# A graph-attention layer on one core: half of the adjacency cast and transposed by DMA instead of transposed by TensorE

### Which function is being tuned?

```python
mean = jnp.mean(H, axis=0); var = jnp.var(H, axis=0)
Hn = (H - mean) * jax.lax.rsqrt(var + BN_EPS) * gamma + beta
Hx = Hn @ Wt + bt
e = jax.nn.sigmoid(Hx @ Hx.T)
mask = jnp.ceil(A * 0.01) > 0
Am = jnp.where(mask, e, NEG_FILL)
Am = Am.at[idx, idx].set(1.0)
Aw = jax.nn.softmax(Am, axis=1)
out1 = _leaky_relu(Hn @ W1 + b1)
out2 = _leaky_relu(Aw @ (Hn @ W2 + b2))
# result: layernorm(x + concatenate([out1, out2], axis=-1)), x = H of 8192 x 128, A = adj of 8192 x 8192, float32
```

### What does the change do?

adj[I, J] no longer goes through SyncE's ring. GpSimd's queue loads it with a cast to bfloat16 into one of four buffers (`adj_c`), and SyncE's queue transposes it from SBUF to SBUF into one of two buffers (`adj_d`), in four calls of 128 x 512 for each visit. VectorE's mask reads `adj_d` in SBUF in place of the PSUM tile. TensorE's `transpose_adj` and its PSUM bank are gone. The steps of GpSimd's work on finished row groups are cut in three and put between its loads. adj[J, I] is loaded as before.

```diff
-        ring = sb("ring", [P, RING, 2, GB, GW], F32)
+        ring_j = sb("ring_j", [P, RING, GB, GW], F32)
+        adj_c = sb("adj_c", [P, CAST, GB, HW], BF16)
+        adj_d = sb("adj_d", [P, TURN, HB, GB, P], BF16)
...
+    HB = 4
+    HW = HB * P
+    CAST, TURN = 4, 2
+    CASTS, TURNS = 1, GB
...
+            def turn(v):
+                sp.wait_ge(adj_cast[v % CAST], 16 * CASTS * (v // CAST + 1))
+                if VISITS[v][0] == VISITS[v][1]:
+                    sp.wait_ge(diag_set, GB * (VISITS[v][0] + 1))
+                if v >= TURN:
+                    sp.wait_ge(masked_i, UT * (v - TURN) + UT)
+                for b in range(GB):
+                    sp.dma_start(adj_d[:, v % TURN, :, b, :], adj_c[:, v % CAST, b, :], transpose=True
+                                 ).then_inc(adj_turned[v % TURN], 16)
+
             for v, (gi, gj) in enumerate(VISITS):
                 s = v % RING
-                if v >= RING:
-                    sp.wait_ge(adjt_ready, UT * (v - RING) + UT)
-                sp.dma_start(ring[:, s, 0, :, :], adj_rows[:, gi * GB:(gi + 1) * GB, gj * GW:(gj + 1) * GW]
-                             ).then_inc(adj_loaded[s][0], 16)
...
+                if gi != gj:
+                    if v >= RING and OFF[UT * (v - RING + 1)]:
+                        sp.wait_ge(masked_j, OFF[UT * (v - RING + 1)])
+                    sp.dma_start(ring_j[:, s, :, :], adj_rows[:, gj * GB:(gj + 1) * GB, gi * GW:(gi + 1) * GW]
+                                 ).then_inc(adj_j_loaded[s], 16)
+                if v:
+                    turn(v - 1)
+            turn(NV - 1)
...
+            def cast(v):
+                gi, gj = VISITS[v]
+                if v >= CAST:
+                    w = v - CAST
+                    pool.wait_ge(adj_turned[w % TURN], 16 * TURNS * (w // TURN + 1))
+                pool.dma_start(adj_c[:, v % CAST, :, :], adj_rows[:, gi * GB:(gi + 1) * GB, gj * GW:(gj + 1) * GW]
+                               ).then_inc(adj_cast[v % CAST], 16)
...
+            for v in range(CAST):
+                cast(v)
+            set_diagonal(0)
+            set_diagonal(2)
+            for i in range(4):
+                first_half(i)
+            for v in range(CAST, NV):
+                cast(v)
+                if v < ROW1 and v % 2 == 0:
+                    set_diagonal(v)
...
+                for i in range(ON_POOL):
+                    if v == min(END[i] + 3, NV - 1):
+                        sums_part(i)
+                    if v == min(END[i] + 4, NV - 1):
+                        mean_part(i)
+                    if v == min(END[i] + 5, NV - 1):
+                        norm_part(i)
...
             def mask_i(u):
+                v, t = divmod(u, UT)
                 dve.wait_ge(split_done, u + 1)
-                dve.wait_ge(adjt_ready, u + 1)
                 if u >= 2:
                     dve.wait_ge(prod_i_done, u - 1)
-                stt(out=p_i[:, u % 2, :], in0=adj_t[:, :], scalar=0.0, in1=f_b[:, u % NF, :],
-                    op0=ALU.is_gt, op1=ALU.mult).then_inc(masked_i, 1)
+                if 2 * t == GB - HB:
+                    dve.wait_ge(adj_turned[v % TURN], 16 * TURNS * (v // TURN + 1))
+                h = 2 * t - (GB - HB)
+                stt(out=p_i[:, u % 2, :], in0=adj_d[:, v % TURN, h:h + 2, :, :].rearrange("p h b n -> p (h b n)"),
+                    scalar=0.0, in1=f_b[:, u % NF, :], op0=ALU.is_gt, op1=ALU.mult).then_inc(masked_i, 1)
...
-            def transpose_adj(u):
-                for h in range(2):
-                    for b in range(GB):
-                        m = nc.tensor.transpose(adj_t[:, o:o + P], upper[:, b, c:c + P], ident_bf[:, :])
```

More of the change, by code:

```diff
@@ L45, in gnn_kernel @@
     RING = 3
+    HB = 4
+    HW = HB * P
+    PW = GW - HW
+    CAST, TURN = 4, 2
+    CASTS, TURNS = 1, GB
     NSC, NF = 3, 4
@@ L128, in gnn_kernel @@
         sc = [pb(f"sc{i}", [P, GW], F32) for i in range(NSC)]
-        adj_t = pb("adj_t", [P, UW], BF16)
         pt_ps = [pb(f"pt_ps{i}", [P, GW], F32) for i in range(2)]
@@ L146, in gnn_kernel @@
             sem("out1_made"))
-        adj_loaded = [[sem(f"adj_loaded{s}_{h}") for h in range(2)] for s in range(RING)]
+        adj_j_loaded = [sem(f"adj_j_loaded{s}") for s in range(RING)]
+        adj_cast = [sem(f"adj_cast{s}") for s in range(CAST)]
+        adj_turned = [sem(f"adj_turned{s}") for s in range(TURN)]
         scores_ready, tanh_done, exp_done, split_done = (
             sem("scores_ready"), sem("tanh_done"), sem("exp_done"), sem("split_done"))
-        adjt_ready, masked_i, masked_j, diag_set = sem("adjt_ready"), sem("masked_i"), sem("masked_j"), sem("diag_set")
+        masked_i, masked_j, diag_set = sem("masked_i"), sem("masked_j"), sem("diag_set")
         pt_ready, pt_copied, prod_i_done, prod_j_done = (
@@ L167, in gnn_kernel, with loads_j @@
         LAST_STEPS = 6 + 3 * NLB
-        def loads_of(v, h):
-            return sum(w % RING == v % RING and (h == 0 or is_off(UT * w)) for w in range(v + 1))
+        def loads_j(v):
+            return sum(w % RING == v % RING and is_off(UT * w) for w in range(v + 1))
         flush_no = {}
@@ L239, in set_diagonal @@
             def set_diagonal(v):
-                pool.wait_ge(adj_loaded[v % RING][0], 16 * loads_of(v, 0))
+                pool.wait_ge(adj_cast[v % CAST], 16 * CASTS * (v // CAST + 1))
                 for b in range(GB):
-                    blk = ring[:, v % RING, 0, b, b * P:(b + 1) * P]
+                    blk = adj_c[:, v % CAST, b, b * P:(b + 1) * P]
                     nc.gpsimd.affine_select(out=blk, in_=blk, compare_op=ALU.not_equal, fill=1.0, base=0,
                                             pattern=[[-1, P]], channel_multiplier=1).then_inc(diag_set, 1)
[L247 to L254, removed]
+            def cast(v):
[5 more added lines that the diff above has]
+                               ).then_inc(adj_cast[v % CAST], 16)
             def bc(v, w):
@@ L266, in row_sums, with sums_part @@
                 return n
[L268 to L271, removed]
+            EPI = 6 + 7 + 3 + 7 + 3
+            def sums_part(i):
+                n = EPI * i
+                lower = res[:, i * GB:(i + 1) * GB, DH:D]
                 acc = acc_s[:, i * GB:(i + 1) * GB, :]
@@ L283, in _, with mean_part @@
                 tt(lower, lower, att[:, :, :], ALU.add).then_inc(epi_step, 1)
-                pool.wait_ge(epi_step, n + 6)
-                n = row_sums(rows, cent, n + 6)
+            def mean_part(i):
+                rows = res[:, i * GB:(i + 1) * GB, :]
+                pool.wait_ge(epi_step, EPI * i + 6)
+                n = row_sums(rows, cent, EPI * i + 6)
                 ts(mean[:, :], cent[:, :, 0], 1.0 / D, None, ALU.mult).then_inc(epi_step, 1)
@@ L290, in _, with norm_part @@
                 tt(sq[:, :, :], cent[:, :, :], cent[:, :, :], ALU.mult).then_inc(epi_step, 1)
-                pool.wait_ge(epi_step, n + 3)
-                n = row_sums(sq, sq, n + 3)
+            def norm_part(i):
+                rows = res[:, i * GB:(i + 1) * GB, :]
+                pool.wait_ge(epi_step, EPI * i + 16)
+                n = row_sums(sq, sq, EPI * i + 16)
                 ts(var[:, :], sq[:, :, 0], 1.0 / D, LN_EPS, ALU.mult, ALU.add).then_inc(epi_step, 1)
@@ L297, in _ @@
                 tt(rows, cent[:, :, :], bc(var[:, :], D), ALU.mult).then_inc(epi_step, 1)
-                n += 3
-                pool.wait_ge(epi_step, n)
+                pool.wait_ge(epi_step, n + 3)
                 pool.dma_start(out_rows[:, i * GB:(i + 1) * GB, :], rows).then_inc(stored, 16)
+            END = {i: v for v, (i, j) in enumerate(VISITS) if i != j and j == NG - 1}
+            ROW1 = 2 * NG - 1
+            for v in range(CAST):
[8 more added lines that the diff above has]
+                    set_diagonal(v)
+                    if v // 2 + 2 < NG:
+                        first_half(v // 2 + 2)
+                for i in range(ON_POOL):
[5 more added lines that the diff above has]
+                        norm_part(i)
             pool.wait_ge(last_step, LAST_STEPS - NLB)
@@ L438, in mask_j @@
                 if t == 0:
-                    dve.wait_ge(adj_loaded[v % RING][1], 16 * loads_of(v, 1))
+                    dve.wait_ge(adj_j_loaded[v % RING], 16 * loads_j(v))
                 if o >= 2:
                     dve.wait_ge(pt_ready, 2 * (o - 1))
-                blk = ring[:, v % RING, 1, 2 * t:2 * t + 2, :].rearrange("p b n -> p (b n)")
+                blk = ring_j[:, v % RING, 2 * t:2 * t + 2, :].rearrange("p b n -> p (b n)")
                 stt(out=p_j[:, o % 2, :], in0=blk, scalar=0.0, in1=f_b[:, u % NF, :],
@@ L579, in make_scores @@
                     mm(o[:, :], j_lo, hx[:, hi:hi + GW], start=False, stop=True).then_inc(scores_ready, 1)
-            def transpose_adj(u):
[L582 to L591, removed]
-                for h in range(2):
-                    for b in range(GB):
```

(7 more changed lines are left out.)

### What does the profiler show before the change?

How to read it: one execution, slowest core, us unless ns; L and a number is a source line. 1 busy time by engine, 2 the same in 40 slices (tenths; PEclk the granted TensorE clock), 3 DMA queues, 4 the chain that set the end, 5 groups by cost and what they waited for, 6 DMA issues and landing times.

```text
span 1158.3 us, 42011 instructions
## 1 busy us (share of the span) xinstructions
PE 1119.5 (97%) x18308; PEld 911.0 (79%) x18308; DVE 1055.2 (91%) x1051; ACT 920.5 (79%) x1345; POOL 471.7 (41%) x495
## 2 busy tenths in 40 slices
PE   5989999999999999999999999999999999999993
PEld 4667878777888888888888888888888888888882
DVE  4789999999998999998999899999898999999996
ACT  3668888888888888888888888888888888888881
POOL 1314444446400540071045027045081545485896
PEclk9999999999999999999999999999999999999997
DMA  9037777669888888888888888888888888888851
GB/s 296 2 117 247 247 242 241 224 223 314 274 251 262 252 270 256 256 258 262 259 254 268 254 256 265 259 253 269 253 261 262 261 262 261 262 262 259 267 180 38
DMA packets 147417, 279.74 MB, mean 242 GB/s; under 512 B 5473, under 2 KB 15329, under 8 KB 147233
## 3 DMA queue, kind: packets, MB, share of 16 engines
q1 hardware_dynamic: 145040, 273.43, 77.1%
q0 software_dynamic: 1040, 3.41, 0.8%
q10 hardware_dynamic: 1152, 0.20, 0.1%
HBM read 272.83 MB, written 4.19 MB: 239 GB/s over the span
## 4 chain that ended last, share of the span: by engine, by line
PE 94%; issue 2%; DVE 2%; ACT 0%; POOL 0%; ACTq 0%; DVEq 0%; POOLq 0%
PE pt_ps L629 19%; PE adj_t L596 10%; PE sc L576 10%; PE sc L575 10%; PE sc L579 10%; PE acc_j L603 6%; PE acc_j L604 6%; PE acc_j L602 6%; PE acc_i L603 5%; PE acc_i L604 5%; PE acc_i L602 5%; PE pt_ps L551 1%; PE acc_i L560 1%; PE acc_j L560 0%; DVE f_b L425 0%
## 5 line engine op out<-in xcount | busy, mean ns | idle before, releaser
L425 DVE TENSOR_TENSOR f_b<-f_b 128x1024 f16<-128x1024 f32 x272 | 391.4, 1439 | 0.0
L352 ACT COPY p_t<-pt_ps 128x512 f32<-128x512 f32 x480 | 257.6, 588 | 141.6 <-PE pt_ps L629 141.6
L338 ACT ACTIVATE f_b<-sc 128x512 f32<-128x512 f32 x544 | 325.0, 598 | 36.7 <-PE sc L579 17.8
L432 DVE SCALAR_TENSOR_TENSOR p_i<-adj_t,f_b 128x1024 f32<-128x1024 bf16 x272 | 330.6, 1215 | 11.7 <-DVE f_b L425 8.1
L343 ACT ACTIVATE f_b<-f_b,cols 128x1024 f32<-128x1024 f32 x272 | 313.7, 1153 | 8.9
L443 DVE SCALAR_TENSOR_TENSOR p_j<-ring,f_b 128x1024 f32<-128x1024 f32 x240 | 297.6, 1240 | 0.0
L629 PE MATMUL pt_ps<-ident_f,p_j 128*128 128x128 f32 x1920 | 256.5, 277 | 0.0
L274 POOL TENSOR_TENSOR rden<-acc_s,minus_one 128x4 f32<-128x4 f32 x13 | 14.7, 1133 | 488.6 <-DVE acc_s L459 478.3
L575 PE MATMUL sc<-xt 128*128 128x512 f16 x544 | 206.4, 379 | 1.2 <-DVE xt L398 1.2
L576 PE MATMUL sc<-xt 128*128 128x512 f16 x544 | 206.4, 379 | 0.0
L579 PE MATMUL sc<-xt 128*128 128x512 f16 x544 | 206.3, 379 | 0.0
(11 more groups left out here) (100 smaller groups left out, 1661.5 us busy)
## 6 DMA issues: line engine op xcount, KB each, us to landing
ring<-in_adj_dram SPq DMA_DIRECT2D x256, 1024.0 KB, 5.5
res<-in_x_dram SPq DMA_DIRECT2D x8, 512.0 KB, 7.4
out_dram<-res POOLq DMA_DIRECT2D x13, 256.0 KB, 3.9
out_dram<-res SPq DMA_DIRECT2D x1, 768.0 KB, 4.1
wt<-in_L_gnn_Wt_dram ACTq DMA_DIRECT2D x1, 64.0 KB, 6.2
w<-in_L_gnn_W_dram ACTq DMA_DIRECT2D x2, 32.0 KB, 6.4
b<-in_L_gnn_b_dram ACTq DMA_DIRECT2D x2, 32.0 KB, 6.0
cols<-in_L_gnn_gamma_dram ACTq DMA_DIRECT2D x1, 0.5 KB, 2.9
```

Of the source, the lines that this page charges most:

```text
L338: nc.scalar.activation(f_b[:, u % NF, h * GW:(h + 1) * GW], sc[(2 * u + h) % NSC][:, :], ACT.Tanh, scale=0.5 / (HS * HS)).then_inc(tanh_do ...
L425: tt(f.bitcast(F16)[:, 0::2], f, f.bitcast(BF16)[:, 1::2], ALU.subtract).then_inc(split_done, 1)
L432: stt(out=p_i[:, u % 2, :], in0=adj_t[:, :], scalar=0.0, in1=f_b[:, u % NF, :], op0=ALU.is_gt, op1=ALU.mult).then_inc(masked_i, 1)
```

### What were the times without the change?

| | |
|---|---|
| median of 3 runs | 1160.04 us (1158.93 to 1160.11) |
| profiled execution: its time, its span | 1160.11 us, 1158.3 us |
| TensorE matmul busy | 1119.5 us (97%) |
| VectorE busy | 1055.2 us (91%) |
| ScalarE busy | 920.5 us (79%) |
| GpSimd busy | 471.7 us (41%) |
| SyncE's queue, share of the 16 DMA engines | 77.1% for 273.43 MB |
| HBM read over the span | 272.83 MB |

### What was expected?

TensorE was taken to bound the kernel. Afterwards DMA needs 8.7 us a visit against 8.24 now; the 0.46 us surplus over 120 off-diagonal visits adds 55 us to 1160, about 1215; predicted 1210 us, between 1085 and 1400.

### What happened to the run time?

The edit cost 35.1% of the run time.

The changed kernel takes 1565.07 us (median of 4 runs, 1560.96 to 1575.51), the kernel before 1160.07 us. The ratio is 1.3507 with a 95% interval of 1.3441 to 1.3573: 405 us slower.

What follows compares the result with a forecast made beforehand.

Steps and rivals of the forecast that it cites:

- what bounded the kernel before: Where the change acts, 500 to 700 us: TensorE busy all 200.00 us; adjacency transposes 116 us of its chain.
- VectorE as the next floor: Without the transposes on TensorE, VectorE keeps all its work, 93% of the stretch, and sets a floor near 1080 us.
- the price of the transposes: On the DMA: half a MiB more per visit from SBUF to SBUF, 1.7 us at the plain rate.
- The sum: DMA per off-diagonal visit: 7.0 us loads plus 1.7 us transposes, 8.7 us against 8.24 before; surplus 55 us over 120 visits.
- the queue and the two buffers: On SyncE's queue: transposes stand behind a 1 MiB load taking 5.4 us to land, two buffers for turned blocks; no size given.
- case of twice the plain rate: On the DMA: if transposes cost twice the plain rate, a visit needs 10.4 us and the time is near 1420.
- VectorE's work as unchanged: On VectorE: it keeps all its work, 93% of the stretch, wanting 7.65 us a visit.
- The rival in the prediction: On the DMA: 260 GB/s is no ceiling, blocks land in time, VectorE sets about 1085 us; chance of faster 0.37.

### Why the prediction had the right side and the wrong size

It forecast slower, 1210 us with a range up to 1400; the kernel took 1565.

The main cause is that the blocks reach VectorE late over the new path, for two reasons: the four transposing transfers of a visit, of which leaving out three brought 186 us, and VectorE holding up GpSimd, which issues the casting loads, for 137 us.

**Right: what bounded the kernel before.** TensorE set its pace. VectorE as the next floor fits its unchanged busy time, 1055.2 us before and 1059.0 us after, but no run came down to that floor.

**Too small: the price of the transposes.** The sum was 7.0 us of DMA for the loads of a visit plus 1.7 us for the transposes at the rate of plain loads, 8.7 us a visit. With the mask reading PSUM and GpSimd's row work moved, so that the casting loads came in good time, the kernel took 1402 us, and an off-diagonal visit after the column stage 9.86 us (1025.6 us over 104 visits). The 1.7 us were too few by the sum's own measure, the time that packets are under way: on SyncE's queue that was 75.8% of 1392.7 us with all transposing transfers and 49.9% of 1214.3 us with one in four, 450 us less for three in each of 136 visits. That is 3.3 us for three and, at the same price, 4.4 us for four. Part of it is the transposing itself: with plain copies of the same bytes in the same pieces the queue's packets took 811 us in place of 1056, and the kernel 84 us less. The sum also took the DMA share for used capacity, and the shares of the changed kernel, up to 1.12, show that it is not.

**Put at nothing: the queue and the two buffers.** The prediction says that the transposes stand behind a load in SyncE's queue and that only two buffers hold turned blocks, but its sum has no term for it. In the kernel of 1402 us this wait set the pace: VectorE's masks free a slot, SyncE issues a load and four transposes (6.4 us), the last lands 7.5 us behind the start of its issue, and only then can VectorE begin the next visit but one: 13.0 us from the slot to the landing, which makes 9.7 us a visit. In the changed kernel itself the same loop paced 53 of 94 visits. The landing takes place beside other traffic, and the shortest took 2.3 us; so how much of the wait is crowding of the DMA and how much the order of the program is open. A third buffer with an earlier issue would tell, but it was run only while VectorE held up GpSimd, where it brought nothing. The forecast's case of twice the plain rate, 1420 us, is near the 1402, but it comes from engine time alone, without this loop, so the closeness is in part luck.

The Trainium skill, "Advanced Engine Details and Errata", X-Bar Transpose (TRN2), has transposing transfers as fast as regular ones. These runs agree in part. With the mask reading PSUM and GpSimd's row work moved, the last transfer of a visit landed 7.5 us behind its issue as a transpose and 8.1 us as a copy; but SyncE took a median of 1414 ns to issue a transpose and 731 ns to issue a copy, and the packets were under way for longer.

**Missed: the mask's operand.** The prediction counted VectorE's work as unchanged, and it is, but not what it does to GpSimd. With the mask read from PSUM, VectorE left GpSimd a gap in every unit. Read from SBUF, all three operations of a unit take two SBUF operands, and GpSimd's operations wait until VectorE reads PSUM or stops: an addition with a mean of 1.5 us took up to 7.5. GpSimd now also issues the casting loads, in program order behind that work, so the loads came late: SyncE waited 223.7 us of 1150 for them before it could issue transposes, and VectorE up to 22 us at a time for blocks. With the mask alone reading a PSUM tile, and all transfers kept, the kernel took 1428 us: 137 us of the loss. Moving GpSimd's row work was worth 26 us more.

Taken away in this order, VectorE's hold on GpSimd, the place of the row work and three of four transposing transfers brought 137 + 26 + 186 = 349 of 405 us. The 56 us that are left, with the fourth transposing transfer in them, are not split further. In another order the terms don't stand by themselves: while VectorE held up GpSimd, plain copies brought 49 us, later row work 72 us, and both together 42 us.

**The rival in the prediction**, that the bandwidth before was only what the kernel asked for and that VectorE would set the pace at 1085 us, fell: VectorE waited 357.8 us in 1150 for turned blocks.

### What carries over to other kernels?

Moving an operand of VectorE from PSUM to SBUF can cost GpSimd its turn even when VectorE's own time does not change (1215 against 1236 ns here). Look at what else GpSimd has to do, above all whether it issues loads behind element-wise work. Work taken from a full engine and given to the DMA needs a price for its kind of transfer, and one for issuing it and waiting for it to land: follow one buffer around, from the instruction that frees it to the one that reads it again, and compare that time with the work that covers it (here 13.0 us, against about 7.7 us of VectorE's work for a visit, 186 us busy in 200 at 8.24 us a visit before). The share of busy DMA does not say how much room is left. When two fixes each bring little, try the run that takes the suspected hold-up away before judging either.

### What was not expected of the hardware?

- GpSimd against VectorE: six additions took 20.4 us beside a VectorE that ran without a gap, seven took 2.85 us after it had stopped.
- The hold-up delayed the program that issues casting loads, not the loads themselves: the median from issue to landing was 8.8 us in the changed kernel and 9.1 us with the mask reading PSUM.
- One transposing transfer of 128 KiB from SBUF to SBUF takes SyncE 1.19 us or more to issue, 1.28 us as the median, 6.18 at most; four are over 5 us of SyncE for each visit. A plain copy of the same bytes took 0.70 us as the median, with the mask reading PSUM.
